# A graph layer and a product-key expert layer on one core: key scale from a bound on the inputs, selection table cut in two, neighbour count kept above zero by TensorE, and new orders of the steps

**Profile.** The page is one execution under the profiler, slowest core; times in us unless marked ns, Lnnn a source line. Parts: engine busy times, 40 slices in busy tenths (PEclk is TensorE's granted clock), DMA queues, the critical chain, the costliest instruction groups (busy, mean ns, idle before and its releaser), DMA issues.

```text
span 451.0 us, 11117 instructions
## 1 busy us (share of the span) xinstructions
PE 420.4 (93%) x2703; PEld 292.9 (65%) x2703; DVE 428.0 (95%) x3090; ACT 354.3 (79%) x634; POOL 336.0 (75%) x822
## 2 busy tenths in 40 slices
PE   1799999999999999999999999999999999996836
PEld 1578657766776677667766776677667766773325
DVE  5785979999999999999999999999999999999995
ACT  3865548898889888988898889888988899846451
POOL 4646174777977897789778977797789777877773
PEclk9999999999999999999999999999999999999778
DMA  8996423354235423552355235522552260000001
GB/s 286 389 423 221 171 89 127 139 177 160 73 143 188 170 70 138 187 170 79 129 188 184 76 116 188 188 83 107 187 188 90 99 211 26 25 1 12 12 12 36
DMA packets 21071, 62.68 MB, mean 139 GB/s; under 512 B 2395, under 2 KB 16526, under 8 KB 17806
## 3 DMA queue, kind: packets, MB, share of 16 engines
q1 hardware_dynamic: 21006, 61.98, 39.5%
HBM read 55.42 MB, written 3.41 MB: 130 GB/s over the span
## 4 chain that ended last, share of the span: by engine, by line
DVE 80%; PE 11%; issue 3%; SPq 2%; DMA 2%; POOL 1%; ACT 1%; DVEq 0%; ACTq 0%
DVE rest L901 23%; DVE s L896 17%; DVE s L906 16%; DVE rem L925 8%; DVE rem L935 8%; DVE top L930 4%; DVE top L920 3%; PE agg_ps L1253 2%; DMA raw<-in_adj_t 2%; PE sim_ps L1119 2%; PE sim_ps L1228 1%; PE agg_ps L1177 1%; PE agg_ps L1176 1%; PE agg_ps L1137 1%; PE agg_ps L1130 1%
## 5 line engine op out<-in xcount | busy, mean ns | idle before, releaser
L1177 PE MATMUL agg_ps<-hi,mask 128*128 128x257 f16 x650 | 146.7, 273 | 0.0
L1176 PE MATMUL agg_ps<-lo,mask 128*128 128x256 f16 x625 | 139.8, 273 | 0.0
L901 DVE MATCH_REPLACE8 rest<-s,sim_sb 128x128 f32<-128x128 f32 x416 | 120.5, 378 | 0.0
L896 DVE MAX8 s<-sim_sb 128x8 f32<-128x128 f32 x416 | 99.5, 376 | 1.1 <-ACT sim_sb L666 1.0
L906 DVE MAX8 s<-rest 128x8 f32<-128x128 f32 x416 | 100.4, 383 | 0.0
L666 ACT ACTIVATE sim_sb<-sim_ps,wsim_scale 128x512 f32<-128x512 f32 x104 | 71.0, 682 | 24.4 <-PE sim_ps L1228 23.8
L1228 PE MATMUL sim_ps<-wsim_hi,x2t_hi 128*128 128x512 f16 x208 | 80.1, 385 | 0.6 <-ACT x2t_hi L659 0.6
L1228 PE MATMUL sim_ps<-wsim_lo,x2t_hi 128*128 128x512 f16 x208 | 79.9, 384 | 0.0
L901 DVE MATCH_VALUE_LOAD rest<-s,sim_sb 128x8 f32 x416 | 74.6, 179 | 0.0
L1177 PEld LDWEIGHTS agg_ps<-hi,mask 128*128 128x128 f16 x650 | 65.1, 100 | 7.7
L1176 PEld LDWEIGHTS agg_ps<-lo,mask 128*128 128x128 f16 x625 | 61.2, 98 | 7.1 <-issue 0.2
(11 more groups left out here) (163 smaller groups left out, 909.2 us busy)
## 6 DMA issues: line engine op xcount, KB each, us to landing
raw<-in_adj_t SPq DMA_DIRECT2D x25, 1664.0 KB, 7.2
x_cur<-in_x SPq DMA_DIRECT2D x25, 128.0 KB, 6.9
out_x<-out_sb SPq DMA_DIRECT2D x25, 128.0 KB, 6.3
xs_cur<-xs SPq DMA_DIRECT2D x24, 128.0 KB, 7.0
xs<-in_x SPq DMA_DIRECT2D x3, 768.0 KB, 7.2
x<-in_wq_t SPq DMA_DIRECT2D x4, 512.0 KB, 10.9
raw<-in_adj_t SPq DMA_DIRECT2D x2, 832.0 KB, 8.7
x<-in_keys_t SPq DMA_DIRECT2D x4, 256.0 KB, 11.8
```

The source lines that it names most:

```text
L896: done = [signal(dve.max(best[k][:, 0:8], sim_sb[:, b, q]), sb_) for k, q in enumerate(rows)]
L901: done[k] = signal(dve.match_replace(rest[:, k], best[k][:, 0:8], sim_sb[:, b, q], TAKEN), sb_)
L1176: pe.matmul(agg_ps[b][:, 0:D], mask[:, b, c], lo[:, c], start=False, stop=False)
L1177: mm = pe.matmul(agg_ps[b][:, 0:D + 1], mask[:, b, c], hi[:, c, 0:D + 1], start=(c == 0), stop=(c == T - 1))
```

**Timings so far.**

| | us |
|---|---|
| time, median of 3 runs | 453.81 (452.12 to 454.34) |
| time of the profiled execution | 452.8 |
| its span in the profile | 451.0 |
| VectorE (DVE) busy | 428.0 |
| TensorE (PE) busy | 420.4 |
| ScalarE (ACT) busy | 354.3 |
| GpSimd (POOL) busy | 336.0 |

**Reference program.**

```python
def graph(x, adj):                      # x is layer-normed on entry
    mask = (adj > 0).astype(x.dtype)
    deg = jnp.sum(mask, axis=1, keepdims=True)
    agg = mask @ x / jnp.maximum(deg, 1.0)
    self_f = x @ W_self + b_self
    nb_f = agg @ W_nb + b_nb
    return jax.nn.relu(jnp.concatenate([self_f, nb_f], axis=-1) @ W_comb + b_comb)

def experts(x):                         # x is layer-normed on entry
    q = (x @ W_q).reshape(b, n, 2, HEADS, DIM_KEY).transpose(2, 0, 1, 3, 4)
    sim = jnp.einsum('pbnhd,hkpd->pbnhk', q, keys)
    sx, ix = jax.lax.top_k(sim[0], TOPK)
    sy, iy = jax.lax.top_k(sim[1], TOPK)
    all_scores = (sx[..., :, None] + sy[..., None, :]).reshape(b, n, HEADS, TOPK * TOPK)
    scores, pk_idx = jax.lax.top_k(all_scores, TOPK)
    h = gelu(jnp.einsum('bnd,bnhkd->bnhk', x, down_embed[pk_idx]))
    h = softmax(scores) * h
    return jnp.einsum('bnhk,bnhkd->bnd', h, up_embed[pk_idx])

x = x + graph(layernorm(x), adj)
x = x + experts(layernorm(x))
```

**Change tried.** The scale of the folded keys is no longer found from the folded products, but from a bound: the largest query weight times the largest key, for each of four groups of rows, summed over the partitions by a matmul with ones. The maxima are taken from the loaded weights, and there are four scales in place of one. The neighbour count gets 2^-100 (times three) added by a matmul of one column, so that the reciprocal is taken from PSUM without a maximum. The last eight candidates of each head, which cannot be among the first eight, are also written by GpSimd straight into the table of the second round, and the first MATCH_REPLACE8 covers the 42 others. GpSimd writes the small first table first. On the last tile the eight heads are selected in one pass rather than two, and VectorE computes the drop of the tile before. The loads, the opening of all engines, and the steps of GpSimd, ScalarE and TensorE have new orders, and the warming matmuls are 16 and 1 in place of 22.

```diff
+HEAD = S - RECTS[-1][1] * RECTS[-1][2]
...
             load_quarter(0)
             load_quarter(1)
+            sp.wait_ge(filled, 8)
+            load_cur(0, 0)
+            load_raw(1, 1)
             load_quarter(2)
             load_quarter(3)
-            sp.wait_ge(filled, 6)
-            load_cur(0, 0)
-            load_raw(1, 1)
             load_cur(1, 1)
...
+            pool.memset(tiny[:], 2.0 ** -100).then_inc(filled, 1)
...
-                for table, rects in ((cand, RECTS), (first, FIRST_RECTS)):
+                tables = ((first[:, b], FIRST_RECTS, first_ready), (cand[:, b], RECTS, None),
+                          (rem1[:, :, HEAD:], RECTS[-1:], cand_ready))
+                for table, rects, ready in tables:
+                    if ready is cand_ready:
+                        at_least(pool, top_ready, t)
                     slot = 0
                     for i0, ni, nj in rects:
-                        o = table[:, b, :, slot:slot + ni * nj].rearrange("p h (i j) -> p h i j", j=nj)
+                        o = table[:, :, slot:slot + ni * nj].rearrange("p h (i j) -> p h i j", j=nj)
                         sx = s16[:, b, 0, :, i0:i0 + ni].rearrange("p h (i o) -> p h i o", o=1)
                         sy = s16[:, b, 1, :, 0:nj].rearrange("p h (o j) -> p h o j", o=1)
                         last = pool.tensor_tensor(o, sx.to_broadcast([P, HEADS, ni, nj]),
                                                   sy.to_broadcast([P, HEADS, ni, nj]), ALU.add)
                         slot += ni * nj
-                last.then_inc(cand_ready, 1)
+                    if ready:
+                        last.then_inc(ready, 1)
...
             def step(i, b, live):
                 if i == T - 1:
                     pairs(i, b)
-                    fall_top(i - 1)
                     fall(i, b)
...
             keep_wsim(0)
+            keep_wab()
             keep_wsim(1)
-            keep_wab()
             keep_cvec()
             keep_self()
+            mean(0, 0)
+            keep_neighbours()
             keep_wsim(2)
+            relu(0)
+            squares_of(0)
             keep_wsim(3)
-            mean(0, 0)
-            keep_wsim(4)
-            keep_neighbours()
-            keep_wsim(5)
-            relu(0)
-            keep_wsim(6)
-            keep_wsim(7)
-            squares_of(0)
             normalise(0)
             keep_x2t(0)
             high_of_wsim(0, 0)
+            keep_wsim(4)
+            keep_wsim(5)
             high_of_wsim(0, 1)
-            high_of_wsim(1)
+            high_of_wsim(1, 0)
+            high_of_wsim(1, 1)
+            high_of_wsim(2)
+            keep_wsim(6)
+            keep_wsim(7)
+            high_of_wsim(3)
             mean(1, 1)
             keep_sim(0, 0, 0)
+            keep_sim(0, 0, 1)
             keep_lhs(1)
-            high_of_wsim(2)
-            high_of_wsim(3)
-            keep_sim(0, 0, 1)
             relu(1)
             keep_sim(0, 0, 2)
+            squares_of(1)
             keep_sim(0, 0, 3)
             keep_h(0, 0)
-            squares_of(1)
             normalise(1)
             keep_x2t(1)
...
-            def largest(n):
-
-                dve.wait_ge(fold_kept, n + 1)
-                dve.tensor_reduce(max8[:, n:n + 1], wsim[:, n % 2, (n // 2) * 512:(n // 2 + 1) * 512], AX.X, ALU.max,
-                                  apply_absolute_value=True).then_inc(max_step, 1)
-
-            def scale_wsim():
-
-                dve.wait_ge(max_step, 8)
-                dve.tensor_reduce(max1[:], max8[:], AX.X, ALU.max).then_inc(max_step, 1)
-                dve.wait_ge(max_turned, 1)
-                dve.tensor_reduce(max0[:], up_ps[0:1, 0:P], AX.X, ALU.max).then_inc(max_step, 1)
-                dve.wait_ge(max_spread, 1)
-                dve.tensor_scalar(wsim_scale[:, 0:1], up_ps[:, P:P + 1], TINY, 2.0 ** -15, ALU.max,
+            def largest_query(g):
+
+                dve.wait_ge(fold_in[g], 32)
+                dve.tensor_reduce(max_wq[:, g:g + 1], wq_in[:, 4 * g:4 * g + 4].rearrange("p q d -> p (q d)"), AX.X,
+                                  ALU.max, apply_absolute_value=True).then_inc(max_step, 1)
+
+            def largest_key(g):
+
+                dve.wait_ge(fold_in[g], 32)
+                dve.tensor_reduce(max_key[:, g:g + 1], keys_in[:, 4 * g:4 * g + 4].rearrange("p q k -> p (q k)"), AX.X,
+                                  ALU.max, apply_absolute_value=True).then_inc(max_step, 1)
+
+            def bound_of_wsim(g):
+
+                dve.wait_ge(max_step, 2 * g + 4)
+                dve.tensor_tensor(bound[:, g:g + 2], max_wq[:, g:g + 2], max_key[:, g:g + 2],
+                                  ALU.mult).then_inc(bound_ready, 1)
+
+            def scale_wsim(g):
+
+                r = slice(g, g + 2)
...
             def count_neighbours(t, b):
                 dve.wait_ge(agg_done, t + 1)
-                dve.tensor_scalar(deg1[:, b:b + 1], agg_ps[b][:, D:D + 1], 1.0, None, ALU.max).then_inc(deg_step, 1)
-
-            def one_over_count(t, b):
-                dve.wait_ge(deg_step, t + 1)
-                dve.reciprocal(rdeg[:, b:b + 1], deg1[:, b:b + 1]).then_inc(rdeg_ready, 1)
+                dve.reciprocal(rdeg[:, b:b + 1], agg_ps[b][:, D:D + 1]).then_inc(rdeg_ready, 1)
...
+            def take(t, b, sb_, hs, best, *others):
+
+                if hs[0] == 0:
+                    dve.wait_ge(first_ready, t + 1)
+                    if best is top:
+                        at_least(dve, drop_ready, t)
                 n = {h: signal(dve.max(best[:, h, 0:8], first[:, b, h]), sb_) for h in hs}
                 if others:
                     others[0]()
+                if hs[0] == 0:
+                    dve.wait_ge(cand_ready, t + 1)
                 for h in hs:
+                    if h == 4 and others:
+                        others[1]()
                     dve.wait_ge(steps[sb_], n[h])
-                    n[h] = signal(dve.match_replace(rem1[:, h], best[:, h, 0:8], cand[:, b, h], TAKEN), sb_)
+                    n[h] = signal(dve.match_replace(rem1[:, h, 0:HEAD], best[:, h, 0:8], cand[:, b, h, 0:HEAD], TAKEN), sb_)
                 if others:
-                    others[1]()
...
+
+            def fall_top(t):
+
+                dve.wait_ge(e16_ready, t)
+                dve.wait_ge(top_ready, t + 1)
+                dve.tensor_tensor(drop[:], top[:], top[:, :, 0:1].to_broadcast([P, HEADS, TOPK]),
+                                  ALU.subtract).then_inc(drop_ready, 1)
...
                 if i == T - 1:
-                    take(i, b, b, 0)
-                    sum_top(i - 1)
-                    one_over_sum(i - 1)
-                    take(i, b, b, 4)
+                    take(i, b, b, range(HEADS), last_top, lambda: fall_top(i - 1),
+                         lambda: sum_top(i - 1), lambda: one_over_sum(i - 1))
                     last_tile()
                     return
...
-            largest(0)
-            largest(1)
+            largest_key(0)
             count_neighbours(0, 0)
-            one_over_count(0, 0)
-            largest(2)
-            largest(3)
-            largest(4)
+            largest_key(1)
+            largest_query(0)
+            largest_query(1)
+            bound_of_wsim(0)
+            largest_key(2)
             first_residual()
-            largest(5)
-            largest(6)
-            largest(7)
-            scale_wsim()
+            largest_query(2)
+            largest_key(3)
+            largest_query(3)
+            bound_of_wsim(2)
+            scale_wsim(0)
+            low_of_wsim(0, 0)
             first_x2t()
-            low_of_wsim(0, 0)
+            keep_first_x2t()
+            scale_wsim(2)
             low_of_wsim(0, 1)
+            low_of_wsim(1, 0)
+            low_of_wsim(1, 1)
             count_neighbours(1, 1)
-            one_over_count(1, 1)
-            low_of_wsim(1)
-            keep_first_x2t()
-            rank(0, 0, 1, 0)
             low_of_wsim(2)
             low_of_wsim(3)
+            rank(0, 0, 1, 0)
...
+                    if c == 0:
+                        pe.wait_ge(filled, 8)
+                        pe.matmul(agg_ps[0][:, D:D + 1], up_rows[:], tiny[:], start=False, stop=False)
...
+            def spread_bound(g):
+
+                if g > 0:
+                    pe.wait_ge(scale_step, 1)
+                pe.wait_ge(bound_ready, g // 2 + 1)
+                pe.matmul(up_ps[:, P + g:P + g + 2], ones[:], bound[:, g:g + 2], start=True,
+                          stop=True).then_inc(bound_spread, 1)
...
                     pe.wait_ge(drop_ready, T - 1)
-                    keep_warm(22)
+                    keep_warm(16)
                     turn_w(i - 2)
                     ascend(i - 2)
+                    keep_warm(1)
...
                 if live(1):
-                    similar(i + 1, (0,))
+                    similar(i + 1, (0,), (0,))
+                    similar(i + 1, (0,), (1,))
```

(205 more changed lines are left out.)

36 lines of the change are left out of this document (14 added, 22 removed).

**Predicted.** VectorE was taken to bound the kernel, with TensorE close behind. From 453.8 us, 3 us (repeated stage), 1.5 us (opening) and 2.5 us (end) were subtracted to give 446.8, say 447.0 us, range 443.5 to 451.0.

**Outcome.** About level: a run takes 0.48% less time than it did.

The changed kernel takes 450.99 us (median of 6 runs, 450.23 to 451.35) against 452.90 us for the kernel before on the same chips (6 runs). The ratio is 0.9952, with a 95% interval of 0.9934 to 0.997: faster by 1.9 us, where 6.8 us were forecast.

The account below looks back on a forecast made before the run.

Parts of the forecast that it names:

- VectorE loses about 0.12 us per tile: Repeated stage: dropping the count's TENSOR_SCALAR saves about 1.7 us, eight fewer columns in the first MATCH_REPLACE8 about 1.9 us.
- this is worth 3 us: Repeated stage: the two savings on VectorE, counted together as 3 us off the kernel's time.
- inside their slack: Repeated stage: GpSimd's extra addition and TensorE's very narrow matmul per tile were taken to fit in those engines' spare time.
- TensorE as the way in which it could fail: TensorE, 4.9 us to spare, sets the pace; late folds start ranking some 4 us later: 457 us; chance slower 0.07.
- The opening, forecast at 1.5 us: Before the repeated stage: the maximum no longer waits for folded products, but VectorE reduces 6,144 columns, not 4,096; 1.5 us gained.
- most of VectorE's 7.2 us of idle time would stay: Opening: most of VectorE's 7.2 us idle stays because the chain through the first tile's layers stays.
- The end, forecast at 2.5 us: Last chain: first table comes first, drop moves to VectorE, 34 warming pieces left (1.8 us less); 2.5 us gained.
- VectorE's tile would end the run: End: after the change VectorE's own last tile was to finish the run, so 2.5 us was counted.
- The time before: Whole kernel before the change: 453.8 us, the start from which the forecast subtracted its gains.

**Why the prediction was wrong.**

**That VectorE loses about 0.12 us per tile** (the count's maximum, and eight columns of the first replacement) **was right.** The period falls from 14.95 to 14.82 us as long as VectorE sets the pace, and stays there with the narrow matmul taken out. How the 0.13 us divide between the two was not run.

**That this is worth 3 us because GpSimd's addition and TensorE's "one very narrow matmul" lie "inside their slack" was wrong; this is the step that failed.** By its busy time TensorE had 4.9 us to spare in 355, some 0.2 us in each of 24 tiles. The narrow matmul costs 0.20 us, more than VectorE had lost. TensorE then needs 15.01 us per tile without waiting for another engine, and VectorE's 14.82 us no longer count. With that matmul taken out, and the one padded node counted as everybody's neighbour in its stead, the kernel took 447.97 us in place of 450.99 us; with a second such matmul in each tile it took 455.49 us. The main cause of the small gain is thus that the change took 0.13 us per tile from the engine that set the pace and put 0.20 us on the one just behind it. GpSimd's part held: with its addition kept and the narrow matmul out, the period was VectorE's 14.82 us. The forecast did name TensorE as the way in which it could fail, but blamed the order of its steps and gave it little weight; the order cost nothing that shows.

The distances of the starts leave TensorE less room than its busy time. One wait of its loads of weights for another engine comes back in every tile of the kernel before, and not in the changed kernel: that for the averaged neighbours, which ScalarE writes (us in total, times, longest).

```profile
PEld tp_ps L1193 <- ACT aggn L632: 8.8, 25, 0.6
```

It holds TensorE up by some 0.06 us a tile: the matmuls that turn these rows (transpose them) take 0.28 us there and 0.22 us in the changed kernel. So in the old order TensorE needed about 14.9 of 14.95 us, an estimate from these distances. The new order, with the bias matmul behind the eight combining matmuls and not ahead of them, gave some 0.1 us back (the eight take 1.82 us, before 1.93 us, from their start to that of the next matmul), and the narrow matmul took 0.20 us.

Why a single column costs 0.20 us could have been seen in the kernel before, around its bias matmul on three rows:

```profile
258.58 0.59 PE L1228 MATMUL sim_ps<-wsim_hi,x2t_lo 128*128 128x512 f16 x2
259.11 0.28 PE L1201 MATMUL ob_bank<-cbias,up_rows 3*128 3x256 bf16 x1
259.31 1.99 PE L1203 MATMUL ob_bank<-wab,lhs 128*128 128x256 f32 x8
261.24 0.70 PE L1248 MATMUL up_ps<-up_sb,wt 50*128 50x256 f32 x2
```

From start to start it took 0.20 us for 256 columns, where an aggregation matmul of 256 columns on 128 rows takes 0.11 us, and the pair ahead of it took 0.53 us, where such a pair takes 0.43 us elsewhere. With the narrow matmul spread over all 128 rows it cost 0.03 us and the kernel took 448.65 us.

**That the busy share of TensorE, 350.12 of 355 us, left it room was a misreading.** When it did not set the pace, with the narrow matmul out, it was busy for 348.11 us; when it did, for 351.31 us. The Trainium skill (Perfetto Trace Analysis, "Identifying the Most-Contended Engine") warns that busy time of matmuls is a bad measure of headroom, and the trace agrees. Of the two measures that it names instead, one is the busy share of the weight loads; that was 239.68 us of 355 before and 239.77 us after, so here it did not tell either, and the measurement decides. What told was the chain of waits, 80% VectorE before and 81% TensorE after, and the distances of starts summed over a tile.

**The opening, forecast at 1.5 us, gave 0.6 us.** The scale taken from a bound no longer waits for the folded products, and that part held: the first tile's normalised rows came 2.7 us earlier (their float16 part began at 39.95 us, before at 42.64 us). But the folded keys are now split into their two parts wholly ahead of the first ranking, and by then the lead was gone: that ranking began at 50.14 us, before at 47.51 us with 2.5 us of the splits still to come. In both kernels VectorE then waits for TensorE's aggregation of the third tile, before and after:

```profile
60.98 0.16 DVE L874 TENSOR_SCALAR deg<-agg_ps 128x1 f32<-128x1 f32 x1 [1.41 <-PE agg_ps L1177]
```

```profile
60.46 0.17 DVE L898 RECIPROCAL rdeg<-agg_ps 128x1 f32<-128x1 f32 x1 [0.66 <-PE agg_ps L1221]
```

After a second wait, for ScalarE's eviction, the second tile's ranking begins at 62.48 us, before at 62.99 us. So the 0.6 us stand behind waits for other engines, and VectorE's earlier work of the opening did not size them; this is read from the waits and was not run. That most of VectorE's 7.2 us of idle time would stay was not so either: 3.1 us of it stayed (1.63 us from 20 to 40 us and 1.44 us from 40 to 56 us), and little of what went became time won.

**The end, forecast at 2.5 us, gave 1.2 us.** The term was sized by the warming matmuls and by the later table of candidates, but VectorE's own last tile was close behind them already: in the kernel before, its last weights were done at 446.10 us (445.89 + 0.21), half a microsecond after the warming had ended (437.62 + 7.96 = 445.58). Those weights came 2.1 us earlier after the change, 1.4 us of it in the end itself. That VectorE's tile would end the run was not right either: TensorE first took the weights of the tile before, which GpSimd had ready at 443.03 us (442.37 + 0.66).

**The time before** was taken as 453.8 us; beside the changed kernel it was 452.9 us. The three terms of 0.6, 0.1 (the repeated stage) and 1.2 us make the measured 1.9 us.

**What to carry to other kernels.**

When two engines run within 0.2 us per tile of each other, add up both sides of a trade per tile: what is taken from the pace-setter counts only down to the other's period. Find that period from the distances between starts, not from busy time. Give a helper matmul the same 128 rows as its neighbours when the array works without a pause. Before splitting a short instruction in two, look at what its consumer does next: if the second half comes later, everything behind that consumer waits for it in every tile. With the maximum and the reciprocal put back 1.1 us apart, in the new order of ScalarE, the kernel took 459.69 us.

**What the runs showed of the hardware.**

A matmul of one column between matmuls on 128 rows cost 0.20 us with three rows and 0.03 us with 128 rows; half of the 0.20 us lay ahead of it, in the distance from the matmul before. On 128 rows its load of weights began 0.10 us ahead of it, during the matmul before; on three rows the load began only with it. The Trainium skill (TensorE: Matmul & The Clock Gate, Part 3, "The mechanism") says of matmuls packed into parts of the array that weight loads overlap running matmuls only when their row groups differ, and also that a load into the background weight buffer is pulled ahead. The traces do not agree with the first as a general rule: aggregation matmuls of 256 columns, each with a new load on the same 128 rows, stood 0.11 us apart though a load was 98 ns long, and it was the matmul on other rows that had a pause on either side.

A loss does not show at once. In the changed kernel TensorE took about 15.0 us per tile from 86.7 us on (its turns of the new rows start at 86.72, 101.73 and 116.74 us), but VectorE kept about 14.82 us until about 220 us and was by then 1.3 us ahead of the kernel before (219.24 us, before 220.53 us). That TensorE had a lead of its own, which it lost at 0.19 us a tile, fits this and was not run. A view of the first half alone would have shown the forecast gain.
